# Two edge loops of a graph network: list rows, dense tiles, expanded terms and own rows handled another way

## The edit

The first loop's list rows are no longer all made ahead: two blocks' tiles are made at the start and each later one two blocks ahead, in the sums of a block, and used from the chip's own memory; the store to DRAM remains for the second loop. The first loop now makes 13 dense tiles (even blocks, 24 before the others), the second 12 (block 23 first). The three bf16 parts of the expanded terms are added by TensorE, with three matmuls of 9 columns in place of one of 27. A node's own row is weighed by ScalarE, and the own logits of all blocks are made once. TensorE's first step is written out ahead of its loop in both cases. Some names of semaphores change, and the order of two instructions in a path that does not run here.

```diff
-        self.k, self.odd, self.id16, self.last = k, odd, id16, T - 3 + odd
+        self.k, self.odd, self.id16, self.last, self.special = k, odd, id16, T - 3 - odd, T - 1 - odd
...
-        return 0 <= t < T - 1 and t % 2 == self.odd
+        return 0 <= t <= self.last and t % 2 == self.odd
 
     def order(self, t):
 
-        return (t + 1) // 2 if t < T - 1 else 0
+        return 0 if t == self.special else (t + 2 - self.odd) // 2
...
+        if loops:
+            own_logits, own = k.sb(ctx, [P, T, 4]), k.sb(ctx, [P, 4, 65])
...
+        def numbers(b):
+            return k.PS[0:ROWS, 6, 260 + P * (b % 2):260 + P * (b % 2) + P]
...
-                if odd:
-                    records(T - 1, eg_last, last_in)
-                if loops:
-                    for g, ts in enumerate(GROUPS):
-                        e.wait_ge(*hot_rows_made.at(g + 1))
-                        e.dma_start(k.PICK[:, ts[0] * P:(ts[-1] + 1) * P],
-                                    hot_rows[:, 0:len(ts) * P]).then_inc(*picks_out.by(16))
+                records(adj.special, special_eg, special_in)
...
-                    if loops:
-                        e.wait_ge(*picks_out.at(16 * (b // 4 + 1)))
-                    e.dma_start(picks[x][:, :], k.PICK[:, b * P:b * P + P]).then_inc(*rows_in[x].by(16))
+                    if not loops:
+                        e.dma_start(picks[x][:, :], k.PICK[:, b * P:b * P + P]).then_inc(*rows_in[x].by(16))
                     e.wait_ge(*lin_out[x].at(16 * (b // 2 + 1)))
                     for n in range(3):
                         e.dma_start(rows[x][:, n * LINE:n * LINE + LINE],
                                     k.LIN[x][n * LINE:n * LINE + ROWS * LINE].rearrange(
                                         "(r c) -> r c", c=LINE)).then_inc(*rows_in[x].by(16))
-                    e.wait_ge(*rows_in[x].at(64 * (b // 2 + 1)))
+                    if loops:
+                        e.wait_ge(*picks_made.at(b + 1))
+                        e.dma_start(k.PICK[:, b * P:b * P + P], picks[x][:, :]).then_inc(*picks_out[x].by(16))
+                    e.wait_ge(*rows_in[x].at((48 if loops else 64) * (b // 2 + 1)))
...
-                        e.tensor_tensor(se[:, :], s4, d, ALU.add).then_inc(*vs.by())
-                        e.wait_ge(*vs.now())
-                        e.scalar_tensor_tensor(se[:, :], se[:, :], 0.2, se[:, :], ALU.mult,
-                                               ALU.max).then_inc(*vs.by())
-                        e.wait_ge(*vs.now())
-                        e.tensor_tensor(se[:, :], se[:, :], dm[:, 4:8], ALU.subtract).then_inc(*self_made.by())
+                        e.tensor_tensor(se[:, :], own_logits[:, b, :], dm[:, 4:8], ALU.subtract).then_inc(*self_made.by())
...
                 def logits(b):
                     lg = lgs[b % 2]
-                    parts = k.PS[:, 4, 0:27 * W].rearrange("p (w s c) -> p w s c", s=3, c=9)
+                    sent = k.PS[:, 4, 0:9 * W].rearrange("p (w c) -> p w c", c=9)
                     e.wait_ge(*expanded.at(b + 1))
-                    e.tensor_copy(terms[:, :, :], parts[:, :, 2, :]).then_inc(*vs.by())
-                    for x in (1, 0):
-                        e.wait_ge(*vs.now())
-                        e.tensor_tensor(terms[:, :, :], terms[:, :, :], parts[:, :, x, :], ALU.add).then_inc(*vs.by())
+                    e.tensor_tensor(lg[:, :, :], hgs[b % 4][:, :, 260:264], sent[:, :, 0:4], ALU.add)
+                    e.tensor_copy(terms[:, :, :], sent[:, :, 4:9]).then_inc(*vs.by())
                     e.wait_ge(*vs.now())
                     e.sem_inc(terms_token.sem, 1)
-                    e.tensor_tensor(lg[:, :, :], hgs[b % 4][:, :, 260:264], terms[:, :, 0:4],
-                                    ALU.add).then_inc(*vs.by())
-                    e.wait_ge(*vs.now())
                     e.scalar_tensor_tensor(lg[:, :, :], lg[:, :, :], 0.2, lg[:, :, :], ALU.mult,
                                            ALU.max).then_inc(*vs.by())
                     e.wait_ge(*vs.now())
-                    e.tensor_tensor(lg[:, :, :], lg[:, :, :], terms[:, :, 4:8],
+                    e.tensor_tensor(lg[:, :, :], lg[:, :, :], terms[:, :, 0:4],
                                     ALU.subtract).then_inc(*logit_made.by())
...
+                def pick_rows(b):
+                    if b < 2:
+                        e.wait_ge(*numbers_spread.at(1))
+                    else:
+                        e.wait_ge(*picked.at(b - 1))
+                        e.wait_ge(*picks_out[b % 2].at(16 * (b // 2)))
+                        if b + 1 < T:
+                            e.tensor_copy(turn_of[:, :], k.lists[:, b + 1:b + 2]).then_inc(*vs.by())
+                    e.tensor_scalar(picks[b % 2][:, :], numbers(b), part[0:ROWS, 0:1], None,
+                                    ALU.is_equal).then_inc(*picks_made.by())
+                    e.wait_ge(*vs.now())
+                    e.wait_ge(*picks_made.now())
+
                 def sums(b):
                     s = k.PS[0:P, sum_bank(b), 0:260].rearrange("p (h c) -> p h c", c=65)
                     e.wait_ge(*summed.at(b + 1))
                     if loops:
-                        e.wait_ge(*self_exp.at(b + 1))
-                        e.tensor_tensor(acc[:, :, :], HA[:, b, 0:260].rearrange("p (h c) -> p h c", c=65),
-                                        ses[b % 3][:, :].unsqueeze(2).broadcast_to([P, 4, 65]),
-                                        ALU.mult).then_inc(*vs.by())
-                        e.wait_ge(*vs.now())
-                        e.tensor_tensor(acc[:, :, :], acc[:, :, :], s, ALU.add).then_inc(*vs.by())
+                        e.wait_ge(*own_made.at(b + 1))
+                        e.tensor_tensor(acc[:, :, :], own[:, :, :], s, ALU.add).then_inc(*own_read.by())
+                        e.wait_ge(*own_read.now())
                     else:
                         e.tensor_copy(acc[:, :, :], s).then_inc(*vs.by())
+                    if loops and b + 2 < T:
+                        pick_rows(b + 2)
                     e.wait_ge(*vs.now())
                     e.sem_inc(sum_token.sem, 1)
                     close.vector_first(e, b, acc)
...
+                    if i == 0:
+                        if loops:
+                            pick_rows(0)
+                            pick_rows(1)
+                        e.sem_inc(sum_token.sem, 1)
+                    if i == 0:
+                        special_hot()
...
+                def own_terms(b):
+                    if loops:
+                        e.wait_ge(*self_exp.at(b + 1))
+                        e.wait_ge(*own_read.at(b))
+                        for h in range(4):
+                            m = e.activation(own[:, h, :], HA[:, b, 65 * h:65 * h + 65], ACT.Copy,
+                                             scale=ses[b % 3][:, h:h + 1])
+                        m.then_inc(*own_made.by())
...
-                        m = e.matmul(k.PS[:, 4, w * 27:w * 27 + 27], DT[:, w, :],
-                                     dms[u % 2][:, :, :].rearrange("p s c -> p (s c)"), start=True, stop=True)
+                        for x in (2, 1, 0):
+                            m = e.matmul(k.PS[:, 4, w * 9:w * 9 + 9], DT[:, w, :], dms[u % 2][:, x, :],
+                                         start=x == 2, stop=x == 0)
...
+                    if loops and u + 2 < T:
+                        e.matmul(numbers(u), turn_of[:, :].broadcast_to([P, ROWS]), k.ident[0:P, 0:P], start=True,
+                                 stop=True)
...
                 e.wait_ge(*set16.at(1))
                 e.sem_inc(terms_token.sem, 1)
-                e.sem_inc(sum_token.sem, 1)
                 adj.tensor_begin(e)
                 turn(0, 1, first=True)
                 if loops:
-                    for g in range(7):
-                        spread_numbers(g)
-                if odd:
-                    e.wait_ge(*last_dt.at(1))
-                    adj.tensor_products(e, dts[1], range(W), 1)
-                    pick(0, 1)
-                    step(0, 1, False, True)
-                else:
+                    for u in range(2):
+                        m = e.matmul(numbers(u), k.lists[:, u:u + 1].broadcast_to([P, ROWS]), k.ident[0:P, 0:P],
+                                     start=True, stop=True)
+                    m.then_inc(*numbers_spread.by())
+                e.wait_ge(*special_dt.at(1))
+                adj.tensor_products(e, dts[1], range(W), 1)
+                if not odd:
                     adj.tensor_products(e, dts[0], adj.FIRST, 1)
-                    pick(0, 1)
+                pick(0, 1)
+                step(0, 1)
+                if not odd:
+                    adj.tensor_cols(e, 1)
                 with e.Fori(0, 5):
-                    for u in range(odd, 4 + odd):
-                        step(u, 5, (u - odd) % 2 == 0, True)
-                for u in range(20 + odd, T - 2):
```

(157 more changed lines are left out.)

## The computation

```python
# layer 0, with self loops
h = (x @ W.T).reshape(N, H, C)
a_s = jnp.einsum('nhc,hc->nh', h, att_src)
a_d = jnp.einsum('nhc,hc->nh', h, att_dst)
e = jax.nn.leaky_relu(a_s[src] + a_d[dst], NEG_SLOPE)
m = jax.ops.segment_max(e, dst, num_segments=N)
p = jnp.exp(e - m[dst])
denom = jax.ops.segment_sum(p, dst, num_segments=N)
msg = (p / (denom[dst] + 1e-16))[:, :, None] * h[src]
out = jax.ops.segment_sum(msg, dst, num_segments=N)
out = jax.nn.elu(out.reshape(N, H * C) + bias) + x
# layer 1 has the same sums over its edges, without self loops
```

## Baseline

| what | us |
|---|---|
| median of the runs | 4856.34 |
| profiled execution, its own time | 4850.27 |
| span of its trace | 4848.6 |
| first edge loop, first table read to last close | 80 to 959 |
| in it, the seven stores of list rows | 91.93 to 139.18 |
| second edge loop | 1272 to about 2135 |
| TensorE busy, share of the span | 3548.3 (73%) |
| VectorE busy | 2671.8 (55%) |
| ScalarE busy | 1622.1 (33%) |
| GpSimd busy | 1297.5 (27%) |

### Profiler output for the unedited kernel

How to read it: one execution, slowest core, us unless ns; L and a number is a source line. 1 busy time by engine, 2 the same in 40 slices (tenths; PEclk the granted TensorE clock), 3 DMA queues, 4 the chain that set the end, 5 groups by cost and what they waited for, 6 DMA issues and landing times. The chain is left out here.

```text
span 4848.6 us, 63957 instructions
## 1 busy us (share of the span) xinstructions
PE 3548.3 (73%) x22446; PEld 2935.5 (61%) x22446; DVE 2671.8 (55%) x6833; ACT 1622.1 (33%) x4188; POOL 1297.5 (27%) x1348
## 2 busy tenths in 40 slices
PE   3366556666345555586989999997999889969796
PEld 3244434455334434365776888886457779959795
DVE  5466556754445555558864888887212433344444
ACT  1133333321122232344544666665111123221131
POOL 6544455255345445500000000000000022210163
PEclk7676666789667767797999999998999989989898
DMA  5333333224333333343500000003445421134324
GB/s 152 83 99 100 99 110 102 82 96 113 99 89 104 101 101 107 109 124 99 135 14 1 1 1 1 1 1 76 122 118 149 163 88 38 37 93 131 129 71 122
DMA packets 200527, 419.54 MB, mean 87 GB/s; under 512 B 58688, under 2 KB 131535, under 8 KB 199716
## 3 DMA queue, kind: packets, MB, share of 16 engines
q1 hardware_dynamic: 139300, 251.73, 19.1%
q0 software_dynamic: 60928, 164.04, 11.6%
HBM read 331.25 MB, written 84.36 MB: 86 GB/s over the span
## 5 line engine op out<-in xcount | busy, mean ns | idle before, releaser
L836 POOL DMA_INDIRECT sb<-features,sb x850 | 832.9, 980 | 767.0 <-DVE sb L901 521.6
L2054 PE MATMUL ps<-sb 128*128 128x125 f32 x5184 | 635.6, 279 | 71.0 <-DVE sb L2118 69.9
L2054 PEld LDWEIGHTS ps<-sb 128*128 128x128 f32 x5184 | 595.0, 192 | 111.7 <-DVE sb L2118 110.4
L3444 ACT ACTIVATE sb<-ps,sb 128x128 f32<-128x128 f32 x784 | 220.3, 375 | 561.2 <-PE ps L3370 426.3
L2085 ACT ACTIVATE sb<-ps 128x125 f32<-128x125 f32 x1296 | 330.0, 272 | 223.7 <-PE ps L2054 194.7
L1205 PE MATMUL ps<-sb 128*125 128x260 f32 x1700 | 397.3, 394 | 7.2 <-PEq L1203 5.4
L619 PE MATMUL ps<-sb 128*125 128x392 bf16 x850 | 274.3, 494 | 171.9 <-issue 84.1
L3370 PE MATMUL ps<-sb 128*128 128x128 f32 x3136 | 387.4, 279 | 11.4 <-DVE sb L3415 8.4
L545 DVE TENSOR_SCALAR sb<-sb 128x782 bf16<-128x782 f16 x425 | 189.2, 494 | 368.8 <-DMA sb<-in_x 129.7
L1205 PEld LDWEIGHTS ps<-sb 128*125 128x125 f32 x1700 | 330.8, 195 | 94.8 <-issue 39.5
L3370 PEld LDWEIGHTS ps<-sb 128*128 128x128 f32 x3136 | 368.7, 194 | 22.5 <-DVE sb L3415 19.5
(11 more groups left out here) (356 smaller groups left out, 5514.1 us busy)
## 6 DMA issues: line engine op xcount, KB each, us to landing
sb<-adj SPq DMA_DIRECT2D x125, 683.6 KB
neg<-sb SPq DMA_DIRECT2D x25, 683.6 KB
adj<-sb SPq DMA_DIRECT2D x25, 683.6 KB
sb<-neg SPq DMA_DIRECT2D x25, 683.6 KB
sb<-rows_y SPq DMA_DIRECT2D x30, 560.0 KB
sb<-in_L_ffn_W SPq DMA_DIRECT2D x16, 1024.0 KB
sb<-features,sb POOLq DMA_INDIRECT x850
sb<-adj SPq DMA_DIRECT2D x125, 79.3 KB
```

Source lines behind the costliest of these rows:

```text
L836: e.indirect_dma_start(hgs[i % 4][:, w, :], None, k.HR, indirect(ids[i % 3][:, w:w + 1])).then_inc(*hg_in[i % 4].by(16))
L2054: return e.matmul(sums(n, g)[:, 0, :], V[:, y, (4, 0, 5, 1, 2, 3)[g], :], self.old_h(n)[:, y, :], start=False, stop=y == 1, skip_group_che ...
L3444: m = e.activation(hts[n % 2][:, c, :], hidden(n, c), ACT.Gelu, bias=cons[n % 4][:, c:c + 1])
```

## Forecast, written ahead of the run

The prediction took no engine as full in the edge loops, with GpSimd's gathers filling half of a 33.3 us block and pacing the start. It summed 4856 - 10 - 12 = 4834 us, range 4798 to 4868.

## On the chip

Change in run time: +2.0%.

The changed kernel takes 4959.65 us (median of 8 runs, 4942.91 to 4964.08), the one before 4858.68 us in the same rounds. The ratio is 1.0203, with a 95% interval of 1.0191 to 1.0216: slower by 101 us, where 22 us faster was forecast, with a range up to 4868.

The account below looks back on a forecast made before the run.

Parts of the forecast that it names:

- I take these as even, give or take 10 us: Steady part of the edge loops: TensorE's expansion growing from 0.61 to 1.8 us balances VectorE's savings, within 10 us.
- Work that lies in that shadow costs little: Edge loops: work during VectorE's 11.87 us wait before a hot tile, every second block, until gather issue ends, costs little.
- The rival: All 50 blocks: the expansion's extra 1.2 us lies on the path, adding 60 us, giving 4894; slower had chance 0.13.
- The start of the first loop: First index list to first sum, 111.5 us before: taking the second loop's shape gains 9 to 12 us, summed as 10.
- the 47 us of list rows: List rows in the first loop's start: removing them gains about 9 us, not 47, since the next blocks' gathers set pace.
- The thirteenth dense tile of the second loop: Near the second loop's end, little hidden: dropping it saves 3.48 us, 3.9 us and some 5 us for fields, 12 us.

## Afterwards

### Why the prediction was wrong

**The main cause.** The measured 101 us come from the expansion alone, less some 11 us that the other parts save: TensorE issues 51 small matmuls with their weight loads for each block instead of 17, to carry the target terms to the edges, and this delays its later results while GpSimd's gathers run. With the expansion alone put back into the changed kernel the time was 4845 us (0.9974 of before); with the split alone put into the kernel before it was 4972 (1.0239). It is TensorE's half of the split: with 34 matmuls more for each block in the expansion and VectorE's additions kept, the kernel before took 4983 us (1.026). The difference of the changed kernel and the one with the expansion put back, 2.29% or 111 us, over 1,700 matmuls is 65 ns for each. A row of the changed kernel's trace prices such a matmul at 28 ns (51 in 1.43 us).

**The step that failed: "I take these as even, give or take 10 us".** This was said of the steady part of both loops, TensorE's longer expansion against what VectorE saves. It priced the 34 more matmuls at 1.2 us for each block, from 17 that took 0.61 us, and took the savings to make up for it. What the whole trade costs is 111 us, and VectorE's saving gives back only 10 (4982.88 against 4972.35 us). The row of 17 in 0.61 us, from which the price came, shows TensorE at its fast pace. In the gathers' time it has two paces: after the change the first 42 matmuls of the expansion went out in 1.26 us, the next nine in steps of 0.7 us. As I read these rows, matmuls added ahead of that point bring the slow pace on earlier for all that follow. Blocks go in pairs of a long and a short one (39.65 and 27.24 us before); in the long one the slow pace now began inside the expansion, and it grew by about 4.9 us. The short one did not grow; there the slow pace began only behind the adding up, in the dense tile's columns. That this is what spares it is read from the rows and was not tried by itself, but 34 matmuls more in its adding up made it 34 us long.

**"Work that lies in that shadow costs little" was the wrong reading of the same wait.** VectorE stood 11.87 us before a hot tile (a one-hot tile for the dense matrix) in the kernel before, until 521.04 us, when the gathers' issue ended. I took that time for one in which TensorE has room. It was a wait for TensorE, whose results came late while the gathers ran:

```profile
514.18 2.84 PE L619 MATMUL ps<-sb 128*125 128x392 bf16 x8
...
520.87 0.95 POOL L836 DMA_INDIRECT sb<-features,sb  x1 [0.30 <-issue]
```

The eight products before this tile end at 517.02, and VectorE goes on 4 us later, as the last gather is issued. So the shadow was where TensorE's work is dear. The code and the page of the profile before said so: a hot tile waits for TensorE's products and for no gathered row, and before the products and the turns TensorE had 171.9 and 341.1 us of idle time, of which the page puts the largest parts down to "issue" and to TensorE's own sequencer (84.1 and 172.5 us), not to another engine.

**The rival had the right sign and too small a price.** The prediction's strongest way to the other side had the 34 matmuls on the path of all 50 blocks, 60 us more, and gave 4894 us. The price for each block was 1.2 us; measured it was 2.2 (111 us over 50 blocks), and nearly all of it fell on every second block, 4.9 us there. A chance of 0.13 for slower was too low with such a rival standing.

**The start of the first loop: forecast 10 us, measured 6.5, kept about 1.** Here the list rows are made block by block and a dense tile is added. From index list to first sum it took 105.0 us instead of 111.5. With the expansion put back, the whole first loop, from its first index list to the next stage, took 876.1 us against 877.2: so of the gain of its start, 6 us there too, the rest was given back by its end. Where is not shown. That the 47 us of list rows would bring little was right.

**The thirteenth dense tile of the second loop: forecast 12 us, measured about 10.** With the expansion put back, the second loop took 850.9 us from its first index list to the next stage's first copy (1277.70 to 2128.57), against 861.5 before (1274.27 to 2135.78). This is nearly all that the other parts of the change bring: 11 us by the medians, half of the 22 that the sum had for them.

**What holds TensorE up.** Shown: it is the indirect gathers and not the amount of traffic. With plain copies of as many bytes from the same queue the 0.7 us steps were gone, a pair of blocks took 45.4 us instead of 72, and the time was 0.8725 of before, while the DMA engines moved 154 GB/s instead of 95. The copies were also issued in half the time and read their rows in order, and these were not told apart. Shown too: added matmuls cost in another place as well. 34 idle ones for each block at the start of the adding up made the kernel before 3.35% slower, more than in the expansion. And it is not the return of TensorE's loop: written out, the changed kernel took 1.0185 of before, with the loop 1.0203. In the Trainium skill, "Runtime: NRT & Kernel Launch", section "Instruction fetch mechanics", a taken branch to a place outside the instruction memory's window stalls the engine; no run here shows such a stall for this loop. Instruction packets on queue q8 appeared only with the loop written out, 12 in 400 us, and the time stayed. Still open: what part of TensorE the gathers hold, whether its supply of instructions, or the way in which its results are reported. Its results arrived as much as 18 us after the last matmul recorded, which steps of issue alone do not explain. None of the six kernels of the experiments separates the two.

### What to carry to other kernels

Where indirect gathers run beside TensorE, count its instructions before its columns: look in its rows for steps at "issue" with the operands long ready, and price every addition of matmuls by one run that adds idle ones there. Three matmuls that add in PSUM for one wider one and two additions of VectorE are a bad exchange there, even where VectorE is the busier engine (121.21 us against 115.95 in 200 here). And a wait that ends as the gathers end need not be a wait for gathered rows; the semaphore in the code tells what it waits for, and one run with plain copies of the same size in place of the gathers shows what hangs on them.

### What the hardware showed that I had not expected

- TensorE issued one to three matmuls every 0.7 us while indirect gathers ran, after having issued 42 in 1.26 us; with plain copies at 154 GB/s it did not.
- The result of an expansion whose last matmul is recorded at 531.8 us reached VectorE at 550.27, and ScalarE got the first turned tile at 550.39, after the last gather had been issued at 546.16.
- A plain copy of 128 rows of 1,056 bytes cost GpSimd 0.56 us to issue, an indirect gather of as many 0.97 and 0.30 more before the next.
- 1,632 idle matmuls of 9 columns (34 for each of 24 blocks, two loops) cost 164 us, 0.10 us each, where 34 of them take 1.0 to 1.1 us in a row at the fast pace.
